# First LayerNorm of tile 0: statistics of four chunks under one root, one ScalarE pass per chunk, transposes banked by chunk pair

### Which function is being tuned?

```python
def _L0_attn_ref(ids, qkv_w, qkv_b, proj_w, proj_b):
    qkv = ids @ qkv_w.T + qkv_b                 # (4, 2048, 48): one head of 16
    q, k, v = jnp.split(qkv, 3, axis=-1)
    wei = jnp.einsum('btd,bsd->bts', q, k)
    wei = jnp.where(tril, wei, jnp.float32(0.0))   # causal, no softmax
    out_h = jnp.einsum('bts,bsd->btd', wei, v)
    return jnp.tile(out_h, (1, 1, N_HEAD)) @ proj_w.T + proj_b

def _L0_ffn_ref(x, ...):
    up_s = jnp.einsum('th,seh->tse', xt, shared_up)         # 2 shared experts
    shared = jnp.einsum('tse,she->th', gelu(up_s), shared_down)
    probs = jax.nn.softmax(xt @ router_w.T, axis=-1)        # 16 routed experts
    gate = top 4 of probs, 0 elsewhere
    up_r = jnp.einsum('th,reh->tre', xt, routed_up)
    routed = jnp.einsum('tre,rhe->th', gelu(up_r) * gate, routed_down)
    return shared + routed

x = _layernorm(x + _L0_attn_ref(x, ...))      # this LayerNorm gives x1
x = _layernorm(x + _L0_ffn_ref(x, ...))
```

### What was edited?

- VectorE takes the statistics of all four chunks of tile 0 in a row; GpSimd takes one root of four columns, and does its first weight piece ahead of it.
- ScalarE makes x1 of chunks 0 and 1 in one pass each, with scale `rstd` and bias `-mean * rstd` (`offset`, a new small VectorE instruction); VectorE makes chunks 2 and 3.
- The transposes of x1 fill one PSUM bank per pair of chunks, and no longer one per half of the features. The high part of the first pair is then a copy on VectorE (tile 0) or ScalarE (tile 1), that of the second pair two copies on ScalarE.
- Tile 1's scores go to two banks, and all of them, the masks and `front_within(1)` come ahead of tile 0's transposes; `front_across(1)` comes behind the first four up matmuls. One filler matmul of six is gone.

```diff
+        def scores_at(p, pair):
+
+            return up_ps[1] if p == 1 and pair == 1 else att[p][SCORES]
+
         proj_at = (((m0, 0), (acc[0], 0), (m2, 0), (up_ps[0], 0)), ((m0, 0), (acc[0], 0), (m2, 0), (acc[1], 0)))
         x1t_banks = [(m1, up_ps[1]), (m0, m2)]
-        BY_ACT = (0, 1, 3)
+        BY_ACT = (0, 1)
         X1_DVE = NCH - len(BY_ACT)
...
-            for a, b in PAIRS:
-                rstd(ln1, 0, a, b)
-            for c, k in BY_POOL[:3]:
+            split_low(*BY_POOL[0])
+            rstd(ln1, 0, 0, NCH)
+            for c, k in BY_POOL[1:3]:
                 split_low(c, k)
...
-            def centre(c):
-
-                act.wait_ge(neg_done, c // 2 + 1)
-                act.activation(x1_tok[:, 0, c, :], projected(0, c), ACT.Identity, bias=neg_mean[:, c:c + 1]).then_inc(centred, 1)
-
-            def scale(c):
-
-                act.wait_ge(centred, BY_ACT.index(c) + 1)
-                act.wait_ge(ln1.rstd_done, 2 * (c // 2 + 1))
-                act.activation(x1_tok[:, 0, c, :], x1_tok[:, 0, c, :], ACT.Copy, scale=ln1.rstd[:, c:c + 1])\
-                    .then_inc(x1_by_act, 1)
+            def act_x1(c):
+
+                act.wait_ge(offset_done, 1)
+                act.activation(x1_tok[:, 0, c, :], projected(0, c), ACT.Identity, bias=offset[:, c:c + 1],
+                               scale=ln1.rstd[:, c:c + 1]).then_inc(x1_by_act, 1)
...
-                for h, ps in enumerate(x1t_banks[p]):
-                    act.wait_ge(x1t_ps, KH * p + h + 1)
-                    act.activation(x1t_hi[:, p, h, :], ps[:, :], ACT.Copy).then_inc(x1hi_done, 1)
+                if p == 1:
+                    act.wait_ge(x1t_ps, 2 * p + 1)
+                    act.activation(x1t_hi[:, p, :, 0:HALF], two_halves(x1t_banks[p][0]), ACT.Copy).then_inc(x1hi_first, 1)
+                act.wait_ge(x1t_ps, 2 * p + 2)
+                for h in range(KH):
+                    act.activation(x1t_hi[:, p, h, HALF:T], two_halves(x1t_banks[p][1])[:, h, :], ACT.Copy)\
+                        .then_inc(x1hi_done, 1)
...
             front_kv(1)
-            centre(0)
-            centre(1)
-            scale(0)
-            scale(1)
-            centre(3)
-            scale(3)
+            for c in BY_ACT:
+                act_x1(c)
             front_x1(0)
...
                     pe.wait_ge(wst_split, 1)
+                    pe.wait_ge(masked, 4)
                 else:
...
                     x1_ready(p, c)
-                    for h, ps in enumerate(x1t_banks[p]):
-                        mm = pe.transpose(ps[:, tokens[c]], x1_tok[:, p, c, widths[h]], ident[:, :])
-                        if c == NCH - 1:
-                            mm.then_inc(x1t_ps, 1)
+                    i = c // 2
+                    for h in range(KH):
+                        mm = pe.transpose(two_halves(x1t_banks[p][i])[:, h, tokens[c % 2]], x1_tok[:, p, c, widths[h]], ident[:, :])
+                    if c % 2:
+                        mm.then_inc(x1t_ps, 1)
...
                 for h in range(KH):
+                    if u == n == 0:
+                        pe.wait_ge(x1hi_first, t + 1)
                     if u == 0:
-                        pe.wait_ge(ready, KH * t + h + 1)
+                        pe.wait_ge(ready, KH * t + (KH, h + 1)[n == 0])
                     for w in ws:
...
                 up_part(0, 0, 0)
+                front_across(1)
                 pe.wait_ge(rt_split, 1)
...
             front_proj(0)
-            keep(6, up_ps[1])
+            keep(5, up_ps[1])
             front_tok(1)
-            front_scores(1)
-            front_x1t(0, (0, 1))
+            for chunks in PAIRS:
+                front_scores(1, range(*chunks))
             front_ds(1)
-            front_x1t(0, (2, 3))
             front_within(1)
-            front_across(1)
+            front_x1t(0, range(NCH))
             opening()
...
             def front_mask(p):
-                dve.wait_ge(scores_ps, NCH * (p + 1))
                 for a, b in PAIRS:
+                    dve.wait_ge(scores_ps, NCH * p + b)
                     dve.tensor_tensor(scores[:, a:b, :],
-                                      att[p][SCORES][:, a * P:b * P].rearrange("p (c t) -> p c t", c=b - a),
+                                      scores_at(p, a // 2)[:, a * P:b * P].rearrange("p (c t) -> p c t", c=b - a),
                                       causal[:, :].unsqueeze(1).to_broadcast([P, b - a, P]), ALU.mult).then_inc(masked, 1)
...
-            def front_moments(p, i):
-                a, b = PAIRS[i]
-                dve.wait_ge(proj_ps, p + 1)
-                stats(ln1, a, b, lambda c: projected(p, c))
-                moments(ln1, p, a, b)
-                var_eps(ln1, p, a, b)
+            def front_x1hi(p):
+
+                dve.wait_ge(x1t_ps, 2 * p + 1)
+                dve.tensor_copy(x1t_hi[:, p, :, 0:HALF], two_halves(x1t_banks[p][0])).then_inc(x1hi_first, 1)
             def front_x1lo(p):
-                for h, ps in enumerate(x1t_banks[p]):
-                    dve.wait_ge(x1hi_done, KH * p + h + 1)
-                    dve.tensor_tensor(x1t_lo[:, p, h, :], ps[:, :], x1t_hi[:, p, h, :].bitcast(F32), ALU.subtract)\
+                for i, (a, b) in enumerate(PAIRS):
+                    if i == 0:
+                        dve.wait_ge(x1hi_first, p + 1)
+                    else:
+                        dve.wait_ge(x1hi_done, KH * (p + 1))
+                    dve.tensor_tensor(x1t_lo[:, p, :, a * P:b * P], two_halves(x1t_banks[p][i]),
+                                      x1t_hi[:, p, :, a * P:b * P].bitcast(F32), ALU.subtract)\
                         .then_inc(x1lo_done, 1)
...
             front_o(0)
-            for i in range(2):
-                front_moments(0, i)
-                negate_means(i)
+            dve.wait_ge(proj_ps, 1)
+            stats(ln1, 0, NCH, lambda c: projected(0, c))
+            moments(ln1, 0, 0, NCH)
+            var_eps(ln1, 0, 0, NCH)
             front_tok(1)
+            front_mask(1)
             dve.wait_ge(ln1.rstd_done, NCH)
-            dve.tensor_scalar(x1_tok[:, 0, 2, :], projected(0, 2), ln1.moments[:, 2, 0:1], ln1.rstd[:, 2:3],
-                              ALU.subtract, ALU.mult).then_inc(ln1.done, 1)
-            front_mask(1)
+            a, b = BY_ACT[0], BY_ACT[-1] + 1
+            dve.scalar_tensor_tensor(offset[:, a:b], ln1.moments[:, a:b, 0], -1.0, ln1.rstd[:, a:b], ALU.mult, ALU.mult)\
+                .then_inc(offset_done, 1)
+            normalise(ln1, 0, *PAIRS[1], lambda c: projected(0, c), x1_tok[:, 0])
             front_state(1)
+            front_x1hi(0)
             dve.wait_ge(rt_hi_done, 1)
```

More of the change, by code:

```diff
@@ L113, in build @@
         b_kept = sb("b_kept", [P, 1])
-        neg_mean = sb("neg_mean", [P, NCH])
+        offset = sb("offset", [P, NCH])
         before = sb("before", [HS, HS])
@@ L157, in build @@
         still, logits_done = sem("still"), sem("logits_done")
-        neg_done, centred, x1_by_act = sem("neg_done"), sem("centred"), sem("x1_by_act")
+        offset_done, x1_by_act = sem("offset_done"), sem("x1_by_act")
         rt_hi_done, rt_split = sem("rt_hi_done"), sem("rt_split")
@@ L174, in build @@
         gatet_done, lgt_done, x1hi_done = sem("gatet_done"), sem("lgt_done"), sem("x1hi_done")
+        x1hi_first = sem("x1hi_first")
         gated, lo_done = sem("gated"), sem("lo_done")
@@ L572, in x1_ready @@
                 else:
-                    pe.wait_ge(ln1.done, X1_DVE + c + 1 if p else 1)
+                    pe.wait_ge(ln1.done, X1_DVE + c + 1 if p else c + 1 - len(BY_ACT))
             def project(p, c):
@@ L655, in front_scores @@
                 for c in chunks:
-                    mm = pe.matmul(att[p][SCORES][:, tokens[c]], kv_t[0:HS, tokens[c]], q_t[0:HS, tokens[c]], start=True, stop=True)
+                    mm = pe.matmul(scores_at(p, c // 2)[:, tokens[c]], kv_t[0:HS, tokens[c]], q_t[0:HS, tokens[c]], start=True, stop=True)
                 mm.then_inc(scores_ps, len(chunks))
@@ L685, in residual @@
                     elif p == 1 and c in BY_ACT[:2]:
-                        pe.wait_ge(centred, c + 1)
+                        pe.wait_ge(x1_by_act, c + 1)
                     elif p == 1 and c == 2:
@@ L915, in var_eps @@
                     .then_inc(ln.var_done, b - a)
-            def negate_means(i):
-                a, b = PAIRS[i]
-                dve.tensor_scalar(neg_mean[:, a:b], ln1.moments[:, a:b, 0], -1.0, None, ALU.mult).then_inc(neg_done, 1)
             def normalise(ln, n, a, b, sums, dst):
@@ L962, in front_o @@
                 dve.tensor_tensor(o_lo[:, :], att[p][OUT][:, 0:P], o_hi[:, :].bitcast(F32), ALU.subtract).then_inc(o_split, 1)
-            def front_moments(p, i):
-                a, b = PAIRS[i]
-                dve.wait_ge(proj_ps, p + 1)
-                stats(ln1, a, b, lambda c: projected(p, c))
-                moments(ln1, p, a, b)
-                var_eps(ln1, p, a, b)
-            def front_x1lo(p):
```

(9 more changed lines are left out.)

### Where does the old version spend its time?

The page is one execution under the profiler, slowest core; times in us unless marked ns, Lnnn a source line. Parts: engine busy times, 40 slices in busy tenths (PEclk is TensorE's granted clock), DMA queues, the critical chain, the costliest instruction groups (busy, mean ns, idle before and its releaser), DMA issues.

```text
span 137.8 us, 2419 instructions; the slowest of 8 cores (137.1 to 137.8 us)
## 1 busy us (share of the span) xinstructions
PE 129.2 (94%) x918; PEld 113.3 (82%) x918; DVE 82.8 (60%) x203; ACT 69.6 (50%) x123; POOL 18.7 (14%) x29
## 2 busy tenths in 40 slices
PE   6989999999899999999999999999999999999920
PEld 6767776778788999888989988999889988999910
DVE  2025279898967969652955435689554545445491
ACT  4034598989947354639365533443535344443100
POOL 7000035949200000000000000022000000000050
PEclk9999999999999999999999999999999999999996
DMA  5799999701799900450002657731300000000004
GB/s 94 173 296 300 323 334 320 244 5 34 208 187 227 252 19 0 103 206 0 0 0 81 221 232 256 300 143 63 97 0 0 0 0 0 5 2 0 0 0 152
DMA packets 6363, 16.80 MB, mean 122 GB/s; under 512 B 816, under 2 KB 1840, under 8 KB 6352
## 3 DMA queue, kind: packets, MB, share of 16 engines
q1 hardware_dynamic: 6352, 16.65, 40.1%
HBM read 15.53 MB, written 1.11 MB: 121 GB/s over the span
## 4 chain that ended last, share of the span: by engine, by line
PE 79%; DVE 9%; DMA 4%; ACT 2%; issue 1%; POOL 1%; SPq 1%; DVEq 0%; POOLq 0%
PE up_ps L749 30%; PE acc L767 19%; PE m L767 17%; DMA x_t<-xt 4%; PE up_ps L566 2%; DVE ln_stats L904 2%; DVE x_tok L925 1%; PE m L712 1%; DVE up_lo L887 1%; DVE pre_ln L1018 1%; POOL ln_rstd L357 1%; PE m L621 1%; ACT x1t_hi L441 1%; DVE out_tok L925 1%; PE up_ps L579 1%
## 5 line engine op out<-in xcount | busy, mean ns | idle before, releaser
L1027 DVE TENSOR_TENSOR h_lo<-h_gelu,h_hi 128x512 fp32r<-128x512 f32 x36 | 24.8, 690 | 19.5 <-ACT h_hi L473 19.3
L473 ACT ACTIVATE h_hi<-h_gelu 128x512 fp32r<-128x512 f32 x36 | 22.7, 630 | 24.4 <-DVE h_gelu L1036 17.8
L462 ACT ACTIVATE h_gelu<-up_ps 128x512 f32<-128x512 f32 x36 | 21.2, 593 | 21.2 <-PE up_ps L749 20.3
L1036 DVE TENSOR_TENSOR h_gelu<-h_gelu,gates 128x512 f32<-128x512 f32 x32 | 22.0, 689 | 14.5 <-ACT h_gelu L462 13.7
L749 PE MATMUL up_ps<-x1t_hi,up_hi 128*128 128x512 f32 x72 | 28.7, 399 | 0.0
L749 PE MATMUL up_ps<-x1t_hi,up_lo 128*128 128x512 f32 x72 | 28.4, 395 | 0.0
L749 PE MATMUL up_ps<-x1t_lo,up_hi 128*128 128x512 f32 x72 | 22.4, 392 | 0.0
L357 POOL TENSOR_TENSOR ln_rstd<-ln_var_eps,mhalf 128x2 f32<-128x2 f32 (+2 forms) x8 | 6.2, 793 | 111.8 <-DVE ln_var_eps L914 111.7
L767 PE MATMUL acc<-dn_hi,h_hi 128*128 128x256 f32 x72 | 20.4, 283 | 0.5 <-DVE x_tok L925 0.5
L767 PE MATMUL m<-dn_hi,h_lo 128*128 128x256 f32 x72 | 20.4, 283 | 0.0
L767 PE MATMUL m<-dn_lo,h_hi 128*128 128x256 f32 x72 | 20.4, 283 | 0.0
(11 more groups left out here) (164 smaller groups left out, 158.5 us busy)
## 6 DMA issues: line engine op xcount, KB each, us to landing
gates<-gate_dram SPq DMA_DIRECT2D x16, 512.0 KB, 9.5
gates<-up_t SPq DMA_DIRECT2D x5, 384.0 KB, 12.8
gates<-down_t SPq DMA_DIRECT2D x5, 384.0 KB, 13.2
x_t<-xt SPq DMA_DIRECT2D x4, 256.0 KB, 6.9
x_tok<-xt_prefix SPq DMA_DIRECT2D x2, 512.0 KB, 7.3
out<-out_tok SPq DMA_DIRECT2D x3, 256.0 KB, 2.5
h_gelu<-up_t SPq DMA_DIRECT2D x1, 384.0 KB, 8.9
h_gelu<-down_t SPq DMA_DIRECT2D x1, 384.0 KB, 9.8
```

The costliest lines, as they stand in the source:

```text
L462: act.activation(h_gelu[:, (NE * t + u) % NHG, :], up_ps[u % NUP][:, :], ACT.Gelu).then_inc(gelu_done, 1)
L473: act.activation(h_hi[:, u % RING, :], h_gelu[:, g % NHG, :], ACT.Copy).then_inc(hi_done, 1)
L1027: dve.tensor_tensor(h_lo[:, u % RING, :], h_gelu[:, (NE * t + u) % NHG, :], h_hi[:, u % RING, :].bitcast(F32), ALU.subtract).then_inc(lo_d ...
L1036: dve.tensor_tensor(held, held, gates[:, r, :], ALU.mult)\
```

### How fast was the old version?

| | before |
|---|---|
| time, median of 2 runs | 140.77 us (139.91 to 141.62) |
| the profiled execution's own time | 139.54 us |
| its span on the slowest core | 137.8 us (137.1 to 137.8 on the eight) |
| PE busy in the span | 129.2 us (94%) |
| DVE busy | 82.8 us (60%) |
| ACT busy | 69.6 us (50%) |
| POOL busy | 18.7 us (14%) |
| mean granted clock of TensorE, per core | 0.987 to 0.995 |

### What was predicted before the run?

An engine-hopping chain before 36 us, then TensorE without a wait, was taken to set the end. Terms 0.6 - 0.2 + 0.3 gave about 0.7 us later; forecast 141.2 us, range 139.8 to 142.5 us.

### What happened to the run time?

The kernel now needs 1.8% more time.

| | before | after |
|---|---|---|
| time, median | 140.98 us (10 runs, from 139.63) | 143.10 us (11 runs, from 142.30) |
| ratio, with its 95% interval | | 1.0179 (1.0118 to 1.0239) |
| the profiled execution's own time | 139.54 us | 142.72 us |
| spans of its eight cores | 137.1 to 137.8 us | 138.3 to 141.0 us |

What follows compares the result with a forecast made beforehand.

Steps and rivals of the forecast that it cites:

- what tile 0's front loses reaches the end nearly whole: Tile 0's front to the last matmul: its gain or loss reaches the end if ScalarE's and VectorE's part moves with it.
- the sum: Whole front: x1 0.6 us later, minus 0.2 us for smaller copies, plus 0.3 us for crossing matmuls, about 0.7 us later.
- The crossing matmuls behind the first up matmuls: TensorE, ahead of ScalarE's next copy for VectorE's weight piece: up to 0.42 us long, adding 0.2 to 0.4 us.
- The root of four columns: Tile 0's LayerNorm: 1.33 us against 0.70 us for two columns, ending about 0.3 us later, at 21.0 us.
- variances 0.2 us earlier: Tile 0's merged statistics: one small instruction fewer, which may bring the variances 0.2 us forward.
- x1 whole 0.6 us later: Tile 0, behind root, offset and two ScalarE passes of at most 0.51 us: x1 whole near 22.0 us, 0.6 us later.
- the transposes of the late chunks were the last ones anyway: TensorE, tile 0's x1: the late chunks' transposes already came last before the change; no size of its own.
- Smaller high-part copies give back 0.2 us: ScalarE, x1's second pair: two copies smaller than the earlier two of 1.09 us, giving back about 0.2 us.
- Masks and the first weight piece fall into the root's time: Tile 0's front: the earlier masks and first weight piece fall where the chain waits for the root; no term added.
- The chain through VectorE's weight piece: From x1's high part on ScalarE (22.00 us) through VectorE's weight piece (24.76 us) and router to the down matmul at 35.41 us.
- The prediction's way to come out even: VectorE's weight piece starts at 24.3 us in place of 24.76 us, through an early root and less ScalarE work; time 140.3 us.

### Why was the prediction wrong?

The change cost 1.8% (ratio 1.0179, 1.0118 to 1.0239; 143.10 against 140.98 us). The prediction of 141.2 us, in a range up to 142.5 us, had the direction and not the size. The main cause is twofold. The chain through the front is 1.21 us longer on every core (19.22 against 18.01 us from the first statistics of tile 0 to the first down matmul), of which the late crossing matmuls (`front_across(1)`, tile 1's products with the running state) are 0.84 us: with them put back ahead of the first up matmuls it was 18.38 us. And on about a third of the cores (21 of 64) TensorE's granted clock fell from 1.00 to 0.50, 2.4 to 1.2 GHz, which cost such a core 21.41 - 19.22 = 2.19 us more; each execution after the change had at least one such core, and the slowest of eight sets the time. The fall goes with the new LayerNorm, whose first chunk of x1 comes later: the LayerNorm alone brought it on 5 of 16 cores, the new orders alone on 1 of 32. With four filler matmuls added, three of them ahead of the transposes, and the crossing matmuls back, no core fell and the kernel took 140.93 us, ratio 1.002 (0.9972 to 1.0068); without the fillers it took 142.84 us, though its chain was 0.29 us shorter.

- **That what tile 0's front loses reaches the end nearly whole: right.** The time from the first down matmul to the end stayed at 102.1 to 102.4 us, and TensorE's wait for tile 1's x1 at the first down matmul at 0.5 us.
- **The step that failed most: TensorE's clock had no term in the sum.** The prediction took every matmul at the speed of the kernel before, whose clock was 1.00 from 17 to 36 us on all eight cores. After the change TensorE waits 0.33 us for x1 ahead of the transposes and 0.56 us for its high part behind them, where before it had none of 0.3 us or more from 18 to 25 us. On the core that fell, the clock was down from about 21.6 us, after small matmuls and the first of these waits, and the first four up matmuls took 2.04 us of the chain against 1.15 us. Putting four fillers in (one of them the sixth that was removed) brought it to 0 of 32 cores; the sixth alone did not (3 of 16 fell). The Trainium skill, in "TensorE: Matmul & The Clock Gate", section "What's actually happening", describes the throttled state as the default from which activity releases the engine, at 1.2 and 2.4 GHz; both levels and the effect of the fillers agree with it.
- **The crossing matmuls behind the first up matmuls, put at 0.2 to 0.4 us: under-sized.** They cost 0.84 us, with fillers and without. ScalarE waited 0.70 us for them ahead of `o_hi` (the high part of tile 1's attention output), and its program has fixed order, so `lg_t`, which the router needs, moved by the same 1.2 us as `o_hi`.
- **The root of four columns, put at 1.33 us and 0.3 us later: wrong sign.** The duration was borrowed from tile 1's root; here it took 1.03 us, and it ended 3.16 us after the first statistics against 3.32 us. Even with 1.33 us and variances 0.2 us earlier the prediction's own figures give 0.4 us.
- **x1 whole 0.6 us later: 0.42 us.** The two ScalarE passes took 0.56 us each by the trace, behind the offset. That the transposes of the late chunks were the last ones anyway, as the prediction had it, missed that four of the eight had been done before: after the change all eight follow x1's first chunk, 1.25 us later than before.
- **Smaller high-part copies give back 0.2 us: too little.** ScalarE's high part started 0.80 us later and ended 0.36 us later, as half of it is VectorE's: 0.44 us came back.
- **The sum and the forecast.** The terms give 0.7 us, which on the 140.77 us then known is 141.5 us; the forecast of 141.2 us is 0.3 us under it, for no stated reason. The chain alone measured 1.21 us, and the clock came on top.
- **Masks and the first weight piece fall into the root's time: right to within 0.1 us, and worth nothing.** The weight piece ended 1.35 us before the root started. The second mask outlasted it: the root ended at 20.61 us on core 5 and VectorE's offset started behind the mask at 20.68 us. Before the change the router's chain did not wait for either.
- **The chain through VectorE's weight piece: right before, not after.** The prediction's way to come out even was an earlier start of that piece. It (128x768) took 1.80 us before, with GpSimd in a piece of its own, and 0.98 us after, when GpSimd's ended 0.17 us behind its start. VectorE then waited 0.74 us for the router's logits, which came over ScalarE's `lg_t` and TensorE. A gain at the weight piece could therefore not have offset the late `o_hi`. The Trainium skill, in "SBUF — State Buffer", section "SBUF: two separate sides", has VectorE and GpSimd lock a shared pair of ports for whole instructions when VectorE reads two SBUF operands and GpSimd reads SBUF too; the two durations agree.

The parts don't add. The orders alone, on the old LayerNorm, made the stretch 19.13 us; the LayerNorm alone, on the old orders, 19.28 us; both together 19.22 us. Each delays the same point, ScalarE's way to `o_hi`: the orders by the late crossing matmuls, the LayerNorm by the first chunk, which comes 1.2 us later and holds up TensorE. The new order does tile 1's work in that wait and hides most of it: with the crossing matmuls in their old place it leaves 0.37 us.

What stays open: which feature of TensorE's stretch decides the fall. The same program fell on one core and not on another, and the orders alone (1 of 32) hardly brought it, though they have waits of 0.34 and 0.67 us as well, for the masks and for the high part, and leave TensorE no busier (1.66 us from 20 to 22 us, 1.33 us from 22 to 24 us). That the new LayerNorm brings the fall and the fillers stop it is shown; that it does so by TensorE's wait for the later first chunk is not tested by itself. The fall is not new either: executions of the kernel before show it on 1 of 104 cores. What part of the 2.5 us belongs to the clock is not measured by itself either; the chain's 1.21 us is 0.9%, and the rest of the 1.8% is left for it. Part of the scatter is neither: some cores have their first statistics near 19.2 us instead of 17.4 us, as core 0 did in the profiled execution after the change (span 140.7 us at a clock of 0.986). As the slowest core sets the time, a late start on one core and a fall on another do not add, so the 2.19 us need not all show.

### What carries over to other kernels?

When a change moves work on TensorE, write down which other engine's program stops at the result; a group of small matmuls of 0.4 us put behind four large ones cost 0.84 us, as ScalarE's fixed order carried its wait on to all that followed. Replacing two small roots by a large one moved the first chunk far more than the last (1.23 against 0.40 us with the LayerNorm alone), so look at who begins with the first. And a program that runs on eight cores takes the time of the core whose clock falls: look at the granted clock of all cores, not of one.

### What did the runs show of the hardware?

- The root on GpSimd of four columns took 1.03 us in tile 0 and 1.33 us in tile 1, in the same program; that of two columns took 0.70 us.
- With one program and the same busy time of TensorE (1.60 of 2 us), one core fell to a granted clock of 0.50 and others did not. It stayed there for about 7 us on core 1, through stretches in which TensorE was busy for all of the 2 us. A core that fell lost 2.19 to 2.70 us of its stretch (21.41 against 19.22 us after the change; 21.98 against 19.28 us with the LayerNorm alone).
- At full clock the stretch from the first statistics to the first down matmul repeats to 0.03 us over the eight cores of the kernel before (17.99 to 18.02 us), although the device time scatters by 2 us. Such a stretch settles a question of 0.1 us that the times can't.
